# Ternary weights of a feed-forward layer: the compare with the negative threshold moves from VectorE to POOL

## The edit

The helper that did both steps becomes two. compare() can run on either engine and writes to one of four buffers (two before); quantise() does the second step on VectorE. The first four chunks are compared on VectorE as before, chunks 4 to 47 on POOL, in a loop that starts with the feed-forward part; it waits for the chunk to have landed and for the ternary result of four chunks back.

```diff
--- before.py
+++ after.py
@@ -793,6 +793,7 @@
 
 RAW = 8
 EARLY = 4
+BELOW = 4
 SHRINK = 16.0
 FIRST_DOWN = 2 * HT
 
@@ -802,23 +803,22 @@
     return ins["ffn_w"][q % 2, q // 2] if q < FIRST_DOWN else ins["ffn_w"][2, q - FIRST_DOWN]
 
 
-def quantise(nc, dve, keep, chunks):
-
-    raw, below, thr = keep["raw"], keep["below"], keep["thr"]
-    for a in range(chunks.start, chunks.stop, 2):
-        pair = range(a, min(a + 2, chunks.stop))
-        for q in pair:
-            matrix = q % 2 if q < FIRST_DOWN else 2
-            dve.wait_ge(keep["raw_in"][q % RAW], 16 * (q // RAW + 1))
-            reached(dve, keep["raw_used"], q - 1)
-            nc.vector.tensor_scalar(below[:, q % 2, :], raw[:, q % RAW, :], thr[:, 3 + matrix:4 + matrix], None,
-                                    ALU.is_lt).then_inc(keep["below_done"], 1)
-        for q in pair:
-            matrix, j = (q % 2, q // 2) if q < FIRST_DOWN else (2, q - FIRST_DOWN)
-            dve.wait_ge(keep["below_done"], q + 1)
-            nc.vector.scalar_tensor_tensor(out=keep["ternary"][:, matrix, j, :], in0=raw[:, q % RAW, :],
-                                           scalar=thr[:, matrix:matrix + 1], in1=below[:, q % 2, :], op0=ALU.is_gt,
-                                           op1=ALU.subtract).then_inc(keep["raw_used"], 1)
+def compare(nc, eng, on, keep, q):
+
+    matrix = q % 2 if q < FIRST_DOWN else 2
+    eng.wait_ge(keep["raw_in"][q % RAW], 16 * (q // RAW + 1))
+    reached(eng, keep["raw_used"], q - BELOW + 1)
+    on.tensor_scalar(keep["below"][:, q % BELOW, :], keep["raw"][:, q % RAW, :],
+                     keep["thr"][:, 3 + matrix:4 + matrix], None, ALU.is_lt).then_inc(keep["below_done"], 1)
+
+
+def quantise(nc, dve, keep, q):
+
+    matrix, j = (q % 2, q // 2) if q < FIRST_DOWN else (2, q - FIRST_DOWN)
+    dve.wait_ge(keep["below_done"], q + 1)
+    nc.vector.scalar_tensor_tensor(out=keep["ternary"][:, matrix, j, :], in0=keep["raw"][:, q % RAW, :],
+                                   scalar=keep["thr"][:, matrix:matrix + 1], in1=keep["below"][:, q % BELOW, :],
+                                   op0=ALU.is_gt, op1=ALU.subtract).then_inc(keep["raw_used"], 1)
 
 
 def cross_block(nc, ins, keep, x1_dram):
@@ -1134,7 +1134,10 @@
                 if isinstance(n, int) and n >= ALL:
                     ffn_scales(n - ALL)
                 if isinstance(n, int) and n == ALL + 3:
-                    quantise(nc, dve, keep, range(0, EARLY))
+                    for q in range(EARLY):
+                        compare(nc, dve, nc.vector, keep, q)
+                    for q in range(EARLY):
+                        quantise(nc, dve, keep, q)
                 if s == 5 and live(n, SLOTS, ALL):
                     dve.wait_ge(m["ss_done"], i)
                     reached(dve, m["rn_raw"], i - 1)
@@ -1419,9 +1422,10 @@
             for b in range(NB):
                 for j in range(HT):
                     if b == 0:
-                        quantise(nc, dve, keep, range(min(EARLY + 2 * j, FIRST_DOWN), min(EARLY + 2 * j + 2, FIRST_DOWN)))
+                        for q in range(EARLY + 2 * j, min(EARLY + 2 * j + 2, FIRST_DOWN)):
+                            quantise(nc, dve, keep, q)
                     else:
-                        quantise(nc, dve, keep, range(FIRST_DOWN + j, FIRST_DOWN + j + 1))
+                        quantise(nc, dve, keep, FIRST_DOWN + j)
                     hidden(b * HT + j)
                     if b + 1 < NB and j in turn_after:
                         split_low((b + 1) * KT + turn_after[j])
@@ -1451,6 +1455,8 @@
 
         @block.gpsimd
         def _(pool):
+            for q in range(EARLY, CHUNKS):
+                compare(nc, pool, nc.gpsimd, keep, q)
             for n in range(TILES):
                 pool.wait_ge(m["chain"], 3 * n + 3)
                 reached(pool, m["y_done"], n)
@@ -1503,7 +1509,7 @@
         hold(whole, "x2_rows", [P, TILES, D], F32)
         hold(whole, "raw", [P, RAW, D], F32)
         hold(whole, "ternary", [P, 3, HT, D], BF16)
-        hold(whole, "below", [P, 2, D], BF16)
+        hold(whole, "below", [P, BELOW, D], BF16)
         hold(whole, "gate_s", [P, HT], F32)
         hold(whole, "up_s", [P, HT], F32)
         hold(whole, "down_s", [P, D], F32)
```

## The computation

```python
def _bitlinear(x, w, scale):
    w_abs = jnp.abs(w)
    thr = jnp.mean(w_abs) * 0.7
    wq = jnp.sign(w) * (w_abs > thr).astype(w.dtype)
    return jnp.einsum('bsd,od->bso', x, wq * scale)
gate = _bitlinear(x, gate_w, gate_scale)      # x: 1024 tokens x 512
up = _bitlinear(x, up_w, up_scale)            # gate_w, up_w: 2048 x 512
hidden = jax.nn.silu(gate) * up
out = _bitlinear(hidden, down_w, down_scale)  # down_w: 512 x 2048
```

## Baseline

| what | us |
|---|---|
| median of 3 runs | 1057.34 (1057.26 to 1059.84) |
| the profiled execution's own time | 1057.58 |
| its span in the profile | 1055.8 |
| first matmul of the projections, start | 875.0 |
| first matmul of the down projection, start | 994.25 |
| eight matmuls of gate or of up (one projection) | 1.73 |
| one turn (tx, four transposes) at full clock | 0.44 |
| start of h of one tile to start of h of the next, 909.70 to 913.87 | 4.17 |
| PE busy in 900 to 920, 920 to 940, 940 to 960 | 17.95, 17.03, 20.00 |
| DVE busy in the same stretches | 16.52, 16.52, 15.35 |
| POOL busy in each of them | 0.00 |
| chain that ended last, 904.21 to 935.24 | keep_ternary, h, h_hi, h_lo, keep_below by turns |
| the same, 935.38 to 1042.6 | PE alone |

### Its profile

One profiled execution on the slowest core, in us unless ns is written; L12 is line 12 of the kernel. 1 busy time (PEld: TensorE's weight loads), 2 busy tenths in 40 slices (PEclk: granted clock), 3 DMA queues, 4 the chain that ended last, 5 costly groups with the idle time before them and its releaser, 6 DMA issues. The chain is left out here.

```text
span 1055.8 us, 24334 instructions
## 1 busy us (share of the span) xinstructions
PE 953.1 (90%) x9134; PEld 624.1 (59%) x9134; DVE 800.0 (76%) x1487; ACT 495.2 (47%) x1332; POOL 371.3 (35%) x355
## 2 busy tenths in 40 slices
PE   1479999999999999999999599998899959899997
PEld 0366666777777777777776255555555535344443
DVE  6678888688887877778777288889888867877644
ACT  1456565334334334434334278778877723333200
POOL 0578887223222222223222144455545430000000
PEclk9989999999999999999999789999999989999999
DMA  9680000021121121202100130111011003322011
GB/s 356 261 327 2 2 2 22 32 67 55 54 98 42 42 91 42 82 22 81 42 12 31 41 115 31 42 35 31 13 40 40 16 11 122 120 98 60 1 40 40
DMA packets 32292, 70.27 MB, mean 67 GB/s; under 512 B 4448, under 2 KB 6880, under 8 KB 32064
## 3 DMA queue, kind: packets, MB, share of 16 engines
q1 hardware_dynamic: 30704, 67.89, 18.9%
q10 hardware_dynamic: 1488, 1.02, 0.4%
HBM read 64.70 MB, written 4.19 MB: 65 GB/s over the span
## 5 line engine op out<-in xcount | busy, mean ns | idle before, releaser
L443 PE MATMUL pj<-keep_xt_hi,keep_weights 128*128 128x128 f16 x2560 | 235.3, 221 | 5.5 <-DVE by_sin L620 3.2
L443 PE MATMUL pj<-keep_xt_lo,keep_weights 128*128 128x128 f16 x1280 | 225.5, 221 | 0.0
L443 PEld LDWEIGHTS pj<-keep_xt_hi,keep_weights 128*128 128x128 f16 x2560 | 198.4, 99 | 30.8 <-issue 20.4
L772 POOL TENSOR_TENSOR rot<-by_cos,by_sin 128x640 f32<-128x640 f32 x64 | 98.6, 1541 | 214.8 <-DVE by_sin L620 214.8
L727 ACT ACTIVATE probs<-probs,neg_max 128x64 f32<-128x64 f32 x256 | 85.8, 336 | 187.8 <-DVE neg_max L635 187.8
L517 PE MATMUL oacc<-keep_weights,c_hi 128*128 128x512 f16 x512 | 153.4, 381 | 2.5 <-DVE c_lo L652 2.5
L443 PEld LDWEIGHTS pj<-keep_xt_lo,keep_weights 128*128 128x128 f16 x1280 | 126.5, 99 | 0.0
L620 DVE TENSOR_TENSOR by_sin<-pj,keep_sin 64x640 f32<-64x640 f32 x128 | 105.2, 822 | 1.7
L1260 POOL TENSOR_TENSOR p_q<-p_q,q_rcp 128x512 f32<-128x512 f32 x64 | 66.7, 1042 | 99.1 <-DVE q_rcp L1098 97.3
L517 PE MATMUL oacc<-keep_weights,c_lo 128*128 128x512 f16 x256 | 97.5, 381 | 0.0
L517 PEld LDWEIGHTS oacc<-keep_weights,c_hi 128*128 128x128 f16 x512 | 46.7, 98 | 50.2 <-DVE c_lo L652 3.1
(11 more groups left out here) (221 smaller groups left out, 2356.2 us busy)
## 6 DMA issues: line engine op xcount, KB each, us to landing
keep_weights<-in_w_int SPq DMA_DIRECT2D x32, 640.0 KB, 16.7
ffn_in<-in_ffn_w SPq DMA_DIRECT2D x48, 256.0 KB, 3.1
keep_raw<-in_ffn_w SPq DMA_DIRECT2D x48, 256.0 KB, 2.7
keep_weights<-in_x_rows SPq DMA_DIRECT2D x1, 2048.0 KB, 11.1
x_res<-in_x_rows SPq DMA_DIRECT2D x8, 256.0 KB, 2.7
ffn_in<-in_c_rows SPq DMA_DIRECT2D x8, 256.0 KB, 3.6
x_scratch<-keep_x_out SPq DMA_DIRECT2D x8, 256.0 KB, 2.0
keep_x_raw<-x_scratch SPq DMA_DIRECT2D x8, 256.0 KB, 3.5
```

What stands on the lines that cost most here:

```text
L443: last = nc.tensor.matmul(pj[:, at:at + HD], w[:, g, k, at:at + HD], xs[:, k * P:(k + 1) * P], start=(k == 0 and part == 0), stop=(k == KT ...
L772: nc.gpsimd.tensor_tensor(rot[:].rearrange("p (b h q) -> p h b q", b=2, h=GH + 1), by_cos[:].rearrange("p (h b q) -> p h b q", h=GH + 1, b=2),
```

## A guess before measuring

VectorE's round was taken to pace TensorE in the first block. Removing 0.8 us of compares would return 6 us (1051 us); POOL's interference takes 2 back, a likeliest gain of 4: 1053.3 us, between 1050.8 and 1058.0.

## On the chip

New time over old: 0.994, so faster.

The changed kernel takes 1051.52 us (median of 5 runs, 1050.8 to 1053.49) where the kernel before took 1058.6 in the same comparison (median of 5, 1057.26 to 1059.84): a ratio of 0.994, with a 95% interval of 0.9924 to 0.9955, that is 6.4 us less (4.8 to 8.0; the two medians lie 7.1 us apart). The profiled execution took 1052.89 us, with a span of 1050.8.

A forecast was written before the change was run, and what follows sets the result against it.

The forecast's parts named there:

- The main cause: First feed-forward block: VectorE comes round every 4.17 us against TensorE's 3.45 and paces it; 6 us are stall.
- The sum behind the 6 us: Projection stage: 119.2 us against 112.3 of matmuls and transposes; slower first matmuls explain about 0.6, 6 us are stall.
- Nothing to gain in the second block: Second block: one chunk per tile and no stall, so no gain there.
- The size of the gain: First block: POOL's compares delay VectorE about 0.4 us over 14 rounds, giving back 2 of 6 us; likeliest gain 4.
- the remaining lead of VectorE: First block: VectorE's lead over TensorE, netted against the delays from POOL's compares, leaving 2 us given back.
- POOL's price: One compare on POOL, estimated from other 128x512 f32 operations there: 0.9 us, up to 1.04; two fit into a round.
- Who is held up: VectorE's round: the first compare hides beside h, the second delays h_lo by about 0.4 us.
- The way to the other side: POOL's compare costs 1.27 us or more, h_lo waits, round 4.6 us, 14 rounds lose 6: 1064 us; slower 0.14.

## Looking back

### Why the prediction was right, and where its steps missed

The words first. A chunk is a 128x512 piece of the weights, two to a hidden tile. A round is the time from one h to the next in the first block of tokens. A turn is the four transposes of the next block's rows that TensorE makes after every third tile; VectorE then has one subtraction more, the split of the turn. The stage of the projections goes from the first gate matmul to the first down matmul.

**The main cause, as forecast.** The forecast was that VectorE, with two compares and two ternary operations in every round, set TensorE's pace in the first block of the feed-forward part, and that some 6 us of stall were to be had, no more. The stage of the projections went from 118.9 to 112.6 us, 6.3 less, and the kernel from 1058.6 to 1051.5 us (ratio 0.994, 0.9924 to 0.9955). With all compares put back on VectorE, but the four buffers and the lead of four chunks kept, the kernel took 1059.0 us, as before; with the compares from the fifth chunk on left out on any engine 1051.0, as in the change. So what brought the gain is the 0.8 us of work taken from VectorE's round (with buffers enough for POOL, see below), and TensorE's own pace is what ended it.

**The sum behind the 6 us.** It held, with small errors that cancel. The stage before was put at 119.2 us and is 118.9; the first, slower matmuls were put at 0.6 us and cost 0.3. The matmuls and transposes come to 112.3 us with the trace's 1.727 us for a projection; with 1.73, as the sum is written, they are 112.5. The rounds were read as 4.17 us before and 3.4 after, against TensorE's 3.45; but four of 13 rounds are longer on both engines, by 0.6 us for VectorE's split and 0.44 for TensorE's turn. The means are 4.35 before, 4.35 - 0.8 = 3.55 without the compares, and 3.59 for TensorE.

**Nothing to gain in the second block.** It holds: the gate matmuls of its tiles follow each other at 3.45 us before and after, and with no compare at all the stage was no shorter than in the change.

**The size of the gain: the step that missed.** The forecast let POOL's compares delay VectorE by 0.4 us in each of 14 rounds, took the remaining lead of VectorE off that, and so gave 2 of the 6 us back: 1053.3 us as the likeliest time. Measured was the whole 6.3 us of stage. The delay is there, 0.43 us, but in 8 of the 14 rounds only, 3.4 us in all. Of the other six, two are the first, and in four the split of a turn comes between h_lo and the ternary operations, which then start 1.16 us into a compare and are not delayed. So the mean round is 3.83 us, 3.1 us in 13 rounds over TensorE's pace, and VectorE's lead covers that: the gate weights of tile 3 (counted from 0) were ready 3.8 us before their first matmul, those of tile 15, the last, 0.66 us. Where TensorE waits for them that time is 0.15 us, so half a microsecond was left. This term, 2 us forecast and none measured, is why 1051.5 us lies near the lower end of the range of 1050.8 to 1058.0.

**POOL's price: wrong by a factor of about two, without effect.** The compare on POOL was put at 0.9 us, at most 1.04, from operations with other operands. It took 1.56 us alone and up to 2.07 beside VectorE, 3.2 times VectorE's 0.48 even at best. Two of them took 3.1 us alone but 3.8 in the changed kernel (1.78 and 2.07 by turns), more than TensorE's 3.59. The stage did not notice, since POOL had four buffers to run ahead into: each of its compares ended at least 3.1 us before its ternary operation started. With a third one added for every pair of chunks the round became 4.68 us once POOL set it, three times 1.56, and the kernel took 1060.4 us (one run), more than before the change.

**Who is held up.** The forecast had h_lo wait for the second compare. h_lo took 692 ns in every round, as before; the ternary operation was the one that waited.

**The way to the other side.** A compare of 1.27 us or more was to make the round 4.6 us and the kernel 1064 us. The condition came true and the result did not, because the two engines do not exclude each other for the length of a compare: a ternary operation that started 1.16 us into one ran its usual 0.74 us, and the longest delay of any in the changed kernel was 0.43 us. The Trainium skill (SBUF — State Buffer, "SBUF: two separate sides") has the shared ports held for the whole instruction; by that, the ternary operation at 905.81 us would have had to wait for the compare's end at 906.72, and the trace shows it done at 906.55. The measurement decides. That the pair of operations contends at all (the same page, "Who interferes with whom") the traces bear out: with no compares the longest ternary operation was 748 ns.

**What the prediction did not look at: the depth of the ring.** With two buffers in place of four, POOL waited in the first block 11.8 us for a free one in place of 1.5, and VectorE for POOL; the round was 4.07 us, and the kernel took 1054.0 us where the kernel before took 1057.6. That is 3.6 us, and the stage, too, won only 3.6 of the 6.3 us. The other 2.7 need both the move and the two further buffers.

### What to carry to other kernels

Before pricing what a slower second engine does to the pace, write down three numbers: the round of the engine that sets the end, the new round of the one that set it before, and the lead that it starts with; only the excess over all rounds beyond the lead costs time. Work may go to an engine three times as slow if its round comes near that of the pace and the lead covers the rest (here 3.1 us alone, 3.8 with the delays, against 3.6), but then give it enough buffers to run ahead, and expect nothing further: a third compare per pair made the stage 8.6 us longer. Take the mean over rounds that differ, not one of them, and count in how many of them a delay can fall. A gain ends where the next engine's pace begins, so look for that bound (112.3 us of matmuls and transposes for a measured 112.6) first.

### What the runs showed of the hardware

- A compare of 128x512 f32 with a value per partition, out in bf16, takes 1.55 us on POOL with nothing in its way, and 0.48 on VectorE. The Trainium skill (GPSIMD Engine Reference, "Engine selection") calls POOL's rate with one input roughly line rate; this operation took 3.2 times VectorE's time.
- Between POOL's compare and VectorE's operations with two inputs in SBUF the delays go both ways and are short: up to 0.51 us for a compare that starts just after h_lo, up to 0.45 for a ternary operation that starts just after a compare. With three compares per pair, an h_lo that started 0.35 us into a compare took 0.87 us in place of 0.69, and a ternary operation that started 0.71 us into one its usual 0.74. Of what happens inside the compare the traces show nothing; that it reads its input in that first part is an inference.
- Which side waits is a matter of phase. In the changed kernel's first block POOL's compares took 1.78 and 2.07 us by turns (1.92 and 2.07 in every third round) and the ternary operations 0.74, in 8 of 28 cases up to 1.18; where POOL made three per pair and set the round, its compares had a median of 1.56 and the ternary operations one of 1.17.
